# First unit of x by halves, an earlier table load, a new order of loads and products, and a mean by another instruction

## The diff under test

- Unit 0 of x is loaded as two halves of 256 KB, each with its own semaphore wait, and its moments, roots and normalised rows are made by halves. TensorE starts unit 0's first product on half 0's rows.
- ScalarE does a square root of a constant first, ahead of the three loads that it issues (`adj_t`, `gnn_w_sb`, `bias_bc`).
- The loads of units 2 and 3 of x stand ahead of those of `wq`, `wk`, `adj` and the MLP weights, and `ffn_w` ahead of `wv`.
- TensorE waits for the GNN weights and bias only before the second product of unit 0, which now stands ahead of unit 1's first product. It does 13 turns on the identity at the start, not 22.
- The FFN weight's largest magnitude is written onto the diagonal by ScalarE, not by VectorE.
- `mean` is a `scalar_tensor_tensor` with a tile of ones as its second input, where it was a `tensor_scalar`.

The core of the diff (left out are the numbers of semaphore counts that shift, and the half helpers' old places in the later phase, where they do the same work under new arguments):

```diff
@@ -362,19 +363,25 @@
         @block.sync
         def _(sp):
 
-            for par in range(2):
-                sp.dma_start(unit(x_all, par), unit(x_rows, par)).then_inc(x_loaded[par], 16)
+            for b, loaded in ((0, half_loaded), (1, x_loaded[0])):
+                sp.dma_start(half(x_all, 0, b), half(x_rows, 0, b)).then_inc(loaded, 16)
+            sp.dma_start(unit(x_all, 1), unit(x_rows, 1)).then_inc(x_loaded[1], 16)
+            sp.dma_start(ffn_w_sb[:], rows_of(ffn_w)).then_inc(ffn_loaded, 16)
             sp.dma_start(wv_raw.rearrange("p (e d) -> p e d", e=DT), rows_of(wv_turned)).then_inc(wv_loaded, 16)
-            sp.dma_start(ffn_w_sb[:], rows_of(ffn_w)).then_inc(ffn_loaded, 16)
+
+            def load_pair(j):
+                for par in range(2):
+
+                    sp.wait_ge(x_loaded[par], 16 * j)
+                    stand_alone(sp, "sp")
+                    sp.dma_start(unit(x_all, 2 * j + par), unit(x_rows, 2 * j + par)).then_inc(x_loaded[par], 16)
+
+            load_pair(1)
             for dst, src in ((wq_sb, wq), (wk_sb, wk), (adj_nat[:], adj)):
                 sp.dma_start(dst, rows_of(src)).then_inc(att_loaded, 16)
             sp.dma_start(mlp_sb[:], mlp).then_inc(mlp_loaded, 16)
-            with sp.Fori(1, UNITS // 2) as j:
-                for par in range(2):
-
-                    sp.wait_ge(x_loaded[par], 16 * j)
-                    stand_alone(sp, "sp")
-                    sp.dma_start(unit(x_all, 2 * j + par), unit(x_rows, 2 * j + par)).then_inc(x_loaded[par], 16)
+            with sp.Fori(2, UNITS // 2) as j:
+                load_pair(j)
 
 
             def store(k):
...
@@ -541,6 +548,8 @@
         @block.scalar
         def _(act):
 
+            act.wait_ge(consts_ready, 1)
+            act.activation(most[:], eps[:], ACT.Sqrt)
             act.dma_start(adj_t[:], rows_of(adj_turned)).then_inc(adj_loaded, 16)
             act.dma_start(gnn_w_sb[:], rows_of(gnn_w)).then_inc(gnn_loaded, 16)
             act.dma_start(bias_bc, gnn_b.partition_broadcast(P)).then_inc(gnn_loaded, 16)
...
@@ -571,8 +580,13 @@
                 ins.then_inc(ln_rows[n], 1)
 
 
-            act.wait_ge(consts_ready, 1)
-            root(0, 0)
+            def root_half(n, b, moments_of, nth, std_of):
+                act.wait_ge(moments_of, nth)
+                act.activation(std[:, n, b * NT:(b + 1) * NT], mv[:, b * NT:(b + 1) * NT, 1], ACT.Sqrt,
+                               bias=eps[:, 0:1]).then_inc(std_of, 1)
+
+            root_half(0, 0, half_step, 2, half_std)
+            root_half(0, 1, ln_moments[0], 1, ln_std[0])
 
             def move_y(k, par, b):
                 act.wait_ge(y_done, UB * k + b + 1)
...
@@ -594,9 +608,16 @@
                     move_y(k + 2, par, 1)
                 scale_rows(1, k)
 
+            def spread_weight_amax():
+
+                act.wait_ge(amax_parts, 1)
+                act.wait_ge(consts_ready, 2)
+                act.activation(diagonal[:, 1], ident[:], ACT.Copy, scale=amax_p[:, 1:2]).then_inc(amax_spread, 1)
+
+            move_y(0, 0, 0)
             root(0, 1)
-            for b in range(UB):
-                move_y(0, 0, b)
+            move_y(0, 0, 1)
+            spread_weight_amax()
             root(0, 2)
             for b in range(UB):
                 move_y(1, 1, b)
...
@@ -824,15 +840,17 @@
                 for _ in range(count):
                     pe.matmul(psum[:, bank, 0:P], ident[:], ident[:], start=True, stop=True)
 
-            pe.wait_ge(ident_ready, 1)
-            idle_turns(PREP, 22)
+            pe.wait_ge(ident_ready, 3)
+            idle_turns(PREP, 13)
             pe.wait_ge(adj_loaded, 16)
-            pe.wait_ge(gnn_loaded, 32)
 
 
             def y_part(k, par):
-                pe.wait_ge(ln_rows[0], k + 1)
                 for b in range(UB):
+                    if not after(k, 1) and b == 0:
+                        pe.wait_ge(half_step, 4)
+                    else:
+                        pe.wait_ge(ln_rows[0], k + 1)
                     if after(k, 1):
                         pe.wait_ge(y_moved, UB * (k - 1) + b + 1)
                     for e in range(DT):
...
@@ -860,9 +878,10 @@
                 pe.matmul(psum[:, AMAX[of], 0:P], ones[:], diagonal[:, of], start=True, stop=True).then_inc(amax_all, 1)
 
             y_part(0, 0)
+            pe.wait_ge(gnn_loaded, 32)
+            gnn_part(0, 0)
             y_part(1, 1)
             spread_amax(1, 1)
-            gnn_part(0, 0)
             with pe.Fori(1, UNITS // 2) as j:
                 for par in range(2):
                     y_part(2 * j + par, par)
...
@@ -1206,9 +1225,31 @@
                                             ALU.subtract, ALU.mult)
                 ins.then_inc(ln_rows[n], 1)
 
+            def stats_half(b, stats_of):
+                for i in range(b * NT, (b + 1) * NT):
+                    ins = dve.bn_stats(stats[:, i], x_all[:, i, :])
+                ins.then_inc(stats_of, 1)
+
+            def aggregate_half(b, stats_of, nth, moments_of):
+                dve.wait_ge(stats_of, nth)
+                for i in range(b * NT, (b + 1) * NT):
+                    ins = dve.bn_aggr(mv[:, i], stats[:, i])
+                ins.then_inc(moments_of, 1)
+
+            def normalise_half(n, b, std_of, std_nth, rstd_of, nth, rows_of_half):
+                some = slice(b * NT, (b + 1) * NT)
+                dve.wait_ge(std_of, std_nth)
+                dve.reciprocal(rstd[:, n, some], std[:, n, some]).then_inc(rstd_of, 1)
+                dve.wait_ge(rstd_of, nth)
+                for i in range(b * NT, (b + 1) * NT):
+                    ins = dve.tensor_scalar(xn_b[:, i, :], x_all[:, i, :], mv[:, i, 0:1], rstd[:, n, i:i + 1],
+                                            ALU.subtract, ALU.mult)
+                ins.then_inc(rows_of_half, 1)
+
             def mean(n, k):
 
-                dve.tensor_scalar(nmean[:], sums[:], -1.0 / D, None, ALU.mult).then_inc(ln_moments[n], 1)
+                dve.scalar_tensor_tensor(out=nmean[:], in0=sums[:], scalar=-1.0 / D, in1=ones[:, 0:UT],
+                                         op0=ALU.mult, op1=ALU.mult).then_inc(ln_moments[n], 1)
 
             def scale_and_shift(n, k):
                 dve.wait_ge(ln_std[n], k + 1)
...
@@ -1328,15 +1369,21 @@
                 if nxt3:
                     first_rows(k + 3, 1 - par)
 
-            for k in range(3):
-                first_norm(k, k % 2, k // 2)
-                first_rows(k, k % 2)
-                if k == 1:
-
-                    dve.wait_ge(ffn_loaded, 16)
-                    dve.tensor_reduce(amax_p[:, 1:2], ffn_w_sb[:].rearrange("p e d -> p (e d)"), AX.X, ALU.max,
-                                      apply_absolute_value=True).then_inc(amax_parts, 1)
-                    spread_out(1, 1)
+            dve.wait_ge(half_loaded, 16)
+            stats_half(0, half_step)
+            aggregate_half(0, half_step, 1, half_step)
+            dve.wait_ge(x_loaded[0], 16)
+            stats_half(1, ln_stats[0])
+            normalise_half(0, 0, half_std, 1, half_step, 3, half_step)
+            aggregate_half(1, ln_stats[0], 1, ln_moments[0])
+            normalise_half(0, 1, ln_std[0], 1, ln_rstd[0], 1, ln_rows[0])
+            first_norm(1, 1, 0)
+            first_rows(1, 1)
+            dve.wait_ge(ffn_loaded, 16)
+            dve.tensor_reduce(amax_p[:, 1:2], ffn_w_sb[:].rearrange("p e d -> p (e d)"), AX.X, ALU.max,
+                              apply_absolute_value=True).then_inc(amax_parts, 1)
+            first_norm(2, 0, 1)
+            first_rows(2, 0)
             dve.wait_ge(weights_high, 1)
             low(wv_t[1][:].rearrange("p e d -> p (e d)"), wv_raw, wv_t[0][:].rearrange("p e d -> p (e d)"), weights_low)
             phase_a(0, 0, 1)
```

More of the change, by code:

```diff
@@ L283, in adj_ffn_kernel @@
         wv_loaded, att_loaded, mlp_loaded = sem("wv_loaded"), sem("att_loaded"), sem("mlp_loaded")
-        consts_ready, zeros_ready = sem("consts_ready"), sem("zeros_ready")
+        half_loaded = sem("half_loaded")
+        consts_ready = sem("consts_ready")
         ident_ready = sem("ident_ready")
@@ L363, in _ @@
         def _(sp):
-            for par in range(2):
-                sp.dma_start(unit(x_all, par), unit(x_rows, par)).then_inc(x_loaded[par], 16)
+            for b, loaded in ((0, half_loaded), (1, x_loaded[0])):
+                sp.dma_start(half(x_all, 0, b), half(x_rows, 0, b)).then_inc(loaded, 16)
+            sp.dma_start(unit(x_all, 1), unit(x_rows, 1)).then_inc(x_loaded[1], 16)
+            sp.dma_start(ffn_w_sb[:], rows_of(ffn_w)).then_inc(ffn_loaded, 16)
             sp.dma_start(wv_raw.rearrange("p (e d) -> p e d", e=DT), rows_of(wv_turned)).then_inc(wv_loaded, 16)
-            sp.dma_start(ffn_w_sb[:], rows_of(ffn_w)).then_inc(ffn_loaded, 16)
-            for dst, src in ((wq_sb, wq), (wk_sb, wk), (adj_nat[:], adj)):
-                sp.dma_start(dst, rows_of(src)).then_inc(att_loaded, 16)
```

(41 more changed lines are left out.)

## The program it belongs to

```python
x = x + _L0_gnn_ref(_layernorm(x), adj, L0_gnn_weight, L0_gnn_bias)
x = x + _L0_ffn_ref(_layernorm(x), L0_ffn_weight)
x = x + _L1_gnn_ref(_layernorm(x), adj, L1_gnn_Wq, L1_gnn_Wk, L1_gnn_Wv)
x = x + _L1_ffn_ref(_layernorm(x), L1_ffn_W, L1_ffn_b)

def _layernorm(x, axis=-1, eps=1e-05):
    return (x - mean(x)) / sqrt(var(x) + eps)

def _L0_gnn_ref(x, adj, weight, bias):
    y = einsum('nm,bmd->bnd', adj, x)
    return einsum('bnd,do->bno', y, weight) + bias

def _L0_ffn_ref(x, weight):
    # x and weight scaled by 448 / (their largest magnitude), rounded to fp8, multiplied, scaled back
```

## The kernel as it stood

| | |
|---|---|
| time, median of 3 runs | 459.76 us (459.5 to 460.12) |
| time of the profiled execution | 460.23 us |
| its span | 458.4 us |
| mean granted TensorE clock | 0.977 |
| PE busy | 417.7 us (91%) |
| DVE busy | 390.7 us (85%) |
| ACT busy | 320.8 us (70%) |
| POOL busy | 264.5 us (58%) |
| HBM read, written | 11.74 MB, 8.49 MB |

### One profiled run, no edit

The page is one execution under the profiler, slowest core; times in us unless marked ns, Lnnn a source line. Parts: engine busy times, 40 slices in busy tenths (PEclk is TensorE's granted clock), DMA queues, the critical chain, the costliest instruction groups (busy, mean ns, idle before and its releaser), DMA issues.

```text
span 458.4 us, 9589 instructions
## 1 busy us (share of the span) xinstructions
PE 417.7 (91%) x2760; PEld 366.7 (80%) x2760; DVE 390.7 (85%) x1108; ACT 320.8 (70%) x788; POOL 264.5 (58%) x267
## 2 busy tenths in 40 slices
PE   6999999999976889999999999999999999488990
PEld 6887878787865788999999999999999989375540
DVE  3889999999898787999999999999999889885740
ACT  1267778787853466889888988889888987435840
POOL 2442332424201565999999999999999544715105
PEclk9999999999999999999999999999999999969996
DMA  8787000000000000011101110111001111101000
GB/s 253 276 238 219 34 0 0 0 0 0 1 1 0 1 0 3 1 46 46 46 0 46 46 46 3 43 46 46 33 13 46 46 47 46 47 1 51 4 1 12
DMA packets 19493, 20.47 MB, mean 45 GB/s; under 512 B 856, under 2 KB 19344, under 8 KB 19344
## 3 DMA queue, kind: packets, MB, share of 16 engines
q1 hardware_dynamic: 18400, 19.38, 12.8%
q10 hardware_dynamic: 688, 0.66, 0.6%
q0 software_dynamic: 384, 0.19, 0.3%
HBM read 11.74 MB, written 8.49 MB: 44 GB/s over the span
## 4 chain that ended last, share of the span: by engine, by line
PE 55%; DVE 23%; issue 8%; POOL 5%; ACT 4%; DMA 4%; DVEq 2%; ACTq 0%; SPq 0%; POOLq 0%
PE psum L978 9%; PE psum L954 9%; PE psum L944 9%; PE psum L965 8%; DVE stats L1181 5%; DMA x_all<-in_x 4%; DVE amax_u L1304 3%; DVE x_all L1296 3%; PE psum L907 3%; PE psum L926 3%; PE psum L988 2%; PE psum L825 2%; PE psum L1069 2%; POOL q_rows L454 2%; DVE buf_n L1205 1%
## 5 line engine op out<-in xcount | busy, mean ns | idle before, releaser
L421 POOL TENSOR_TENSOR x_all<-x_all,q_rows 128x1024 f32 (+1 forms) x16 | 38.0, 2372 | 80.5 <-DVE buf_n L1205 43.8
L476 POOL TENSOR_TENSOR rel_low<-buf_r,rel_high 128x256 fp32r<-128x256 f32 x64 | 59.4, 949 | 28.7 <-ACT rel_high L662 27.9
L558 ACT ACTIVATE xn_all<-x_all,nmean (+1 forms) x120 | 59.6, 498 | 5.2 <-ACT nmean L641 2.8
L569 ACT ACTIVATE xn_all<-x_all,shift,rstd (+1 forms) x120 | 62.2, 592 | 1.4 <-DVE shift L1223 1.1
L462 POOL TENSOR_TENSOR x_all<-x_all,xn_all (+1 forms) x32 | 45.9, 1456 | 14.3 <-DVE v_high L1715 12.2
L1181 DVE BATCH_NORM_STATS2 stats<-x_all 128x6 f32 (+1 forms) x132 | 46.0, 408 | 7.2 <-DMA x_all<-in_x 6.8
L454 POOL TENSOR_TENSOR q_rows<-buf_t,buf_m 128x512 bf16<-128x512 f32 x30 | 39.9, 1349 | 8.3 <-DVE buf_t L1376 8.3
L840 PE MATMUL psum<-adj_t,buf_n 128*128 128x256 f32 x128 | 29.7, 385 | 3.5 <-DVE buf_n L1205 3.5
L654 ACT CAST qk_t_high<-psum 128x512 fp32r<-128x512 f32 x32 | 18.5, 578 | 20.6 <-PE psum L944 20.6
L634 ACT ACTIVATE buf_n<-x_all,shift,rstd 128x256 f32 (+1 forms) x60 | 32.7, 594 | 0.0
L840 PE MATMUL psum<-adj_t,buf_w 128*128 128x256 f32 x128 | 29.7, 386 | 1.7 <-DVE buf_w L1205 1.5
(11 more groups left out here) (227 smaller groups left out, 1265.4 us busy)
## 6 DMA issues: line engine op xcount, KB each, us to landing
x_all<-in_x SPq DMA_DIRECT2D x16, 512.0 KB, 4.4
out<-x_all SPq DMA_DIRECT2D x16, 512.0 KB, 2.9
mlp_sb<-in_mlp SPq DMA_DIRECT2D x1, 1255.5 KB, 12.2
adj_t<-in_adj_turned ACTq DMA_DIRECT2D x1, 256.0 KB, 4.5
gnn_w_sb<-in_gnn_w ACTq DMA_DIRECT2D x1, 256.0 KB, 6.4
q_t<-in_wv_turned SPq DMA_DIRECT2D x1, 256.0 KB, 9.0
ffn_w_sb<-in_ffn_w SPq DMA_DIRECT2D x1, 256.0 KB, 9.2
buf_r<-in_wq SPq DMA_DIRECT2D x1, 256.0 KB, 8.0
```

What stands on the lines that cost most here:

```text
L476: ins = pool.tensor_tensor(rel_t[1][:, b, m], rel_32[:, b, m], rel_t[0][:, b, m].bitcast(F32), ALU.subtract)
L558: ins = act.activation(xn_all[:, UT * k + i, :], x_all[:, UT * k + i, :], ACT.Square, bias=nmean[:, i:i + 1], accum_out=squares[:, i:i + 1])
L569: ins = act.activation(xn_all[:, UT * k + i, :], x_all[:, UT * k + i, :], ACT.Identity, scale=rstd[:, n, i:i + 1], bias=shift[:, n, i:i + 1])
```

## On the chip

The kernel now needs 0.54% less time.

| | before | after |
|---|---|---|
| time, median | 459.73 us (4 runs, 459.5 to 460.12) | 457.3 us (4 runs, 457.09 to 457.76) |
| profiled execution | 460.23 us | 457.35 us |
| its span | 458.4 us | 455.6 us |
| DVE busy | 390.7 us | 391.0 us |
| HBM read, written | 11.74 MB, 8.49 MB | 11.74 MB, 8.49 MB |

The ratio is 0.9946, with a 95% interval of 0.9934 to 0.9958: 2.4 us faster. That is inside the forecast range and about half of the forecast gain of 4.6 us.

A forecast was written before the change was run, and what follows sets the result against it. The prediction took the first GNN phase to set the time, with its start and then, in the steady part, ScalarE's chain as bounds: 459.8 - 3.0 (start) - 1.6 (mean) = 455.2 us, range 452.6 to 457.6 us.

The forecast's parts named there:

- The start: First GNN phase: unit 2's first product starts near 19.6 us, before at 22.58 us, so 3.0 us earlier.
- 1.28 us table load: At the kernel's start, ahead of ScalarE's DMA issues: adj_t comes at 7.2 to 7.7 us, the bias near 12.2 us.
- TensorE's own order: First GNN phase: unit 0's second product waits for the bias until about 12.2 us; unit 2's first product starts near 19.6.
- The mean: Steady part: 0.17 us in the new form, not 1.17; gain 0.1 to 0.2 us a unit, about 1.6 over 12.
- the chain of copy, squares and root on ScalarE: Steady part: this chain, said not to contain the mean, limits the gain to 0.1 to 0.2 us a unit.
- TensorE's 7.0: Steady part: TensorE needs about 7.0 of a unit's 7.42 us and would bound, at 0.4 us a unit, if ScalarE's chain slackened.
- The end: After the first GNN phase, up to 138 us: what follows waits for all units' largest magnitude and moves with that phase's end.

## Review

### Why the prediction was right or wrong

**The main cause of the 2.4 us** is the earlier start of the first GNN phase. The kernel is 2.8 us shorter in the span, and 2.72 us of it are there when unit 3's first product starts (27.14 us, before 29.86). From there a unit takes 7.42 us before and after. With only the new mean put into the kernel before, the time stayed at 460.08 us beside 460.1. The time of 457.3 us is 2.1 us above the forecast of 455.2, and 1.6 us of that is what the forecast gave to the mean; it lies 0.3 us inside the end of the range.

**The start, forecast at 3.0 us at unit 2, sized wrong twice.** The forecast took ScalarE's DMA issues to stand behind the 1.28 us table load, so that adj_t would land after 7.2 us and the bias at 12.2 us. The trace has the first issue at 1.09 us, during the load, and the two landings at 4.5 and 9.2 us. So unit 2's product came 4.56 us earlier, not 3.0. The forecast had TensorE's own order set that product, behind the bias; in the trace VectorE does, which begins unit 2's moments 4.55 us earlier. Of these, 1.36 us come with unit 1's rows. The other 3.19 come from two parts of the change that the forecast gave no price: the weight's largest magnitude spread by ScalarE instead of VectorE (2.02 us before) and unit 2's load further ahead (1.04 us waited for before). But the forecast ended the start at unit 2, as if all that was won there would reach unit 3. Of the 4.56 us, 1.84 were lost, because the low part of the wv weights, ahead of unit 0's addition on VectorE, waited for ScalarE and then for GpSimd's addition (2.05 us, not 0.68). With that subtraction moved earlier it took 0.68 us, unit 3's product started 1.61 us earlier still, and the kernel took 456.56 us. That the two errors nearly cancelled (3.0 us forecast, 2.7 us measured at unit 3) is luck.

**That wait hides one part of the start, and the division stays open.** With the table load put back behind the first moments, unit 0 started 1.26 us later, unit 3 did not move and the kernel took 457.62 us beside the changed kernel's 457.3, within the noise. With unit 0's halves undone it took 457.82 us, and with the old order of the products 458.14 us, 0.5 and 0.6 us more by the ratios and also within the noise. In the one traced execution of each of these two, unit 3 did come later, by 1.98 and 2.21 us, of which 1.69 us are a product at TensorE's lower clock. So none of these three parts is shown to carry the 2.7 us. The order of the loads and the spreading by ScalarE, to which the traces give 3.19 of the 4.55 us at unit 2, were not undone: that they are the main part is argued and not shown.

**The mean, forecast at 1.6 us over 12 units: this is the step that failed.** It said that the old mean ends only with GpSimd's bias addition, which held, and that "the new form should take 0.17", which did not. It took 1.15 us and ended within 0.03 us of GpSimd's end, as the old one did. Both inputs of the new form lie in SBUF. With the changed kernel's second input moved to PSUM (zeros, added), the mean took 0.16 us in the middle of GpSimd's addition, and the kernel 452.88 us. The Trainium skill, in "SBUF — State Buffer", section "Who interferes with whom", states that a VectorE instruction with two SBUF inputs contends with a GpSimd instruction that reads SBUF, and that one with a single SBUF input outside its two-port modes does not. The trace agrees on both: 1.15 us with `ones` in SBUF, 0.16 us with zeros in PSUM. The number of inputs in SBUF is not all, though: the old mean, a `tensor_scalar`, has only one and waited as long (1.17 us); whether it ran in a two-port mode no row shows. The sign was in the trace of before: `add_gnn`, the form of the new mean with one input in PSUM and one in SBUF, took 0.42 us beside the same GpSimd addition. GpSimd first, then VectorE:

```profile
111.58 2.36 POOL L421 TENSOR_TENSOR x_all<-x_all,q_rows 128x1024 f32 x1 [5.06 <-DVE buf_n L1205]
```

```profile
111.64 0.42 DVE L1296 SCALAR_TENSOR_TENSOR x_all<-psum,x_all 128x256 f32 x1
```

**What binds the steady part with a short mean, named rightly and sized wrong.** The forecast said that with a short mean the chain of copy, squares and root on ScalarE would hold a unit at 0.1 to 0.2 us below 7.42, not at TensorE's 7.0. With the short mean a unit took 7.08 us, 0.34 less. The root was indeed what VectorE waited for (0.28 us idle before the reciprocal), but the chain did contain the mean: the squares began 0.63 us after the start of the copy with the long mean and 0.48 us with the short one. From the start of a unit's first product to VectorE's reciprocal it was 5.29 us with the long mean (106.53 - 101.24) and 4.95 with the short one (102.49 - 97.54). Over 12 units those 0.34 us are 4.1 us. The kernel with the short mean was about 5 us faster than the changed one by the ratios (0.9836 against 0.9946), and 4.5 us in the spans of the traced executions (451.1 against 455.6 us), so most of it is there. TensorE would have allowed little more: with the short mean it is busy in all of the 70 us from 30 to 100 us, against 67.83.

**The end moved with this phase,** as forecast: the product with the largest magnitudes came 2.87 us earlier, the last instruction 2.8.

### What to carry to other kernels

Before one VectorE form is exchanged for another to escape a wait for GpSimd, look where its inputs lie and not only at its name: here the new form waited with both inputs in SBUF (1.15 us) and not with the second in PSUM (0.16), and the old form waited with its one input in SBUF (1.17). Look for a neighbour in the same trace that runs beside the same GpSimd instruction at full speed. An earlier start counts only as far as the next wait that it doesn't move, so follow it, engine by engine, to the first unit of the steady part, including the one-off work placed there (weights split, magnitudes), which may now meet another engine's work. Undo the parts of such a change singly before crediting any of them, and begin with the part that the trace names at the first late instruction.

### What the runs showed of the hardware

- ScalarE's sequencer issued its DMAs during a table load: the load took 0.81 to 2.09 us and the first issue stands at 1.09 us. adj_t landed no later than before (4.5 us, before 0.81 + 4.5 = 5.3).
- A `tensor_tensor` of 128x512 with both inputs in SBUF took 0.68 us alone and 2.05 us when it started 0.85 us into GpSimd's addition; when it started 0.30 us ahead of the addition (13.21 against 13.51 us, with the split moved) it took 0.68, and the addition took 2.59 us where 2.35 is usual: whichever starts second waits.
- TensorE's clock fell to its lower level (1.2 GHz, not 2.4) early in some executions after short idle times. In two profiled ones, an idle time of 1.90 and of 2.23 us behind turns on the identity or unit 0's product was followed by a product at 5.38 us for 16 matmuls, where 3.6 to 3.7 is usual, with a granted clock of 0.72 over 6 us around it. In the kernel before, 1.65 us idle was followed by 3.69 us. In the changed kernel TensorE is hardly idle there (0.25 us before unit 0). Later the product with the largest magnitudes took 0.80 us behind 3.43 us idle, at a granted clock of 0.72 from 135 to 141 us, and in the kernel before 0.49 us behind 3.42 us idle, at 1.00 from 138 to 144: the same idle time gave either level. The two kernels with the early fall, those with the halves and the order undone, are also the ones whose ten times spread by 2.1 and 3.0 us. Their longest runs have the lowest mean granted clocks: 0.969 in the four of 458.9 us and above, against 0.971 to 0.976 in the six others with the halves undone; 0.966 and 0.967 in the three of 459.1 us and above, against 0.969 to 0.973 in the seven others with the order undone. So the clock goes with the spread; where it fell in the runs that were not traced is not known.
